# A selective scan's drive product shared by three engines, and a delta rule's products evacuated by ScalarE

## The diff under test

In the text stage ScalarE copies the B row from PSUM to SBUF. VectorE multiplies two of the three blocks of `du` by B; GpSimd multiplies the third, one state ahead, into an SBUF buffer of two, and ScalarE copies that product into `drive`. TensorE adds the reads of a state one step later than before, two blocks ahead of the next B and C rows and the third behind them.

In the delta stage ScalarE evacuates key and query part of a chunk with one copy, unmasked. VectorE masks the query part of a whole run with two products: of run 0 before the first solve, of run 1 after the second. VectorE's solve of run 0 waits for its systems alone. The moving operand of chunk c+2 is copied just ahead of the evacuation of chunk c.

```diff
@@ text, GpSimd
+                def last_drive(l, n):
+                    at = l * STATES + n + 1
+                    pool.wait_ge(b_ready, at)
+                    if n >= 2:
+                        pool.wait_ge(part_placed, at - 2)
+                    nc.gpsimd.tensor_tensor(part_drive[:, n % 2, :], du[:, LAST, :], b_row[:, n % 2, :], ALU.mult).then_inc(part_made, 1)
+
                 for l in range(LAYERS):
+                    pool.wait_ge(du_ready, l + 1)
+                    last_drive(l, 0)
                     for n in range(STATES):
                         at = l * STATES + n + 1
+                        if n + 1 < STATES:
+                            last_drive(l, n + 1)
                         pool.wait_ge(scanned, at + 2)
@@ text, VectorE
-                        own.announce(nc.vector.tensor_tensor(drive, du[:, :, :], wide(bank[:, BN, :]), ALU.mult), driven, at)
+                        dve.wait_ge(b_ready, at)
+                        own.announce(nc.vector.tensor_tensor(drive[:, 0:LAST, :], du[:, 0:LAST, :], wide(bank[:, BN, :], LAST), ALU.mult), driven, at)
+                        dve.wait_ge(part_placed, at)
@@ text, ScalarE
+                    def copy_b(n):
+                        act.wait_ge(b_psum, l * STATES + n + 1)
+                        nc.scalar.activation(b_row[:, n % 2, :], bank[:, BN, :], ACT.Copy).then_inc(b_ready, 1)
+                    def place_last(n):
+                        act.wait_ge(part_made, l * STATES + n + 1)
+                        act.wait_ge(scanned, l * STATES + n + 2)
+                        nc.scalar.activation(drive[:, LAST, :], part_drive[:, n % 2, :], ACT.Copy).then_inc(part_placed, 1)
+                    copy_b(0)
+                    decays(0)
+                    for n in range(STATES):
+                        place_last(n)
+                        copy_c(n)
+                        if n + 1 < STATES:
+                            copy_b(n + 1)
+                            decays(n + 1)
@@ text, TensorE
                     for n in range(STATES):
+                        if n > 1:
+                            add_read(n - 2, range(LAST))
                         if n + 1 < STATES:
                             b_and_c(n + 1)
-                        if n > 0:
-                            add_read(n - 1)
-                    add_read(STATES - 1)
+                        if n > 1:
+                            add_read(n - 2, (LAST,))
+                    for n in (STATES - 2, STATES - 1):
+                        add_read(n, range(FT))
@@ delta, VectorE
-                def dot_rows(c):
-                    dve.wait_ge(dot_psum[c % 2], c // 2 + 1)
-                    nc.vector.tensor_copy(k_dot[:, :, c, :], dots(c % 2)[:, :, 0:CK])
-                    nc.vector.tensor_tensor(reads[:, :, c, :], dots(c % 2)[:, :, CK:], upto[:, :].unsqueeze(1).to_broadcast([CB, STREAMS, CK]),
-                                            ALU.mult).then_inc(dot_taken[c % 2], 1)
+                def mask_reads(run):
+                    dots_taken(dve, run)
+                    n = RUN_AT[run + 1] - RUN_AT[run]
+                    for half in range(2):
+                        some = reads[:, part(half), of_run(run), :]
+                        ins = nc.vector.tensor_tensor(some, some, upto[:, :].unsqueeze(1).unsqueeze(1).to_broadcast([CB, B, n, CK]), ALU.mult)
+                        ins.then_inc(masked, 1)
...
-                for c in range(NC):
-                    dot_rows(c)
-                dve.wait_ge(a_in[0], 16 * GH)
+                mask_reads(0)
                 solve(0)
                 for c in range(3):
                     key(c)
-                dve.wait_ge(a_in[1], 16 * GH)
                 solve(1)
+                mask_reads(1)
@@ delta, ScalarE
+                for c in range(2):
+                    copy(moving[:, c], kq[:, :, c, :]).then_inc(moving_ready[c], 1)
                 for c in range(NC):
-                    if c >= 2:
-                        act.wait_ge(dot_psum[c % 2], c // 2)
-                    copy(moving[:, c % 2], kq[:, :, c, :]).then_inc(moving_ready[c % 2], 1)
+                    act.wait_ge(dot_psum[c % 2], c // 2 + 1)
+                    if c + 2 < NC:
+                        copy(moving[:, c % 2], kq[:, :, c + 2, :]).then_inc(moving_ready[c % 2], 1)
+                    copy(dot_rows[:, :, :, c, :].rearrange("p w n j -> p n w j"), dots(c % 2).rearrange("p n (w j) -> p n w j", w=2)).then_inc(dot_taken[c % 2], 1)
```

More of the change, by code:

```diff
@@ L416, in text_embedding, with wide @@
          xz_taken, conv_ready, u_ready, xd_psum, xd_ready, dt_psum, e_ready,
-         decay_ready, scanned, c_ready, bc_psum, stack_ready, read_ready, read_free, y_ready, out_psum, x_ready,
-         dve_own, act_own, square_ready, root_ready, a_log_ready, z_ready, w_ready, ln_ready, capped, driven) = m.sems(*(
+         decay_ready, scanned, c_ready, b_psum, bc_psum, stack_ready, read_ready, read_free, y_ready, out_psum, x_ready,
+         dve_own, act_own, square_ready, root_ready, a_log_ready, z_ready, w_ready, ln_ready, capped, driven,
+         du_ready, b_ready, part_made, part_placed) = m.sems(*(
             "performer_in padding xn_ready xnT_psum xnT_ready xz_psum "
             "xz_taken conv_ready u_ready xd_psum xd_ready dt_psum e_ready "
-            "decay_ready scanned c_ready bc_psum stack_ready read_ready read_free y_ready out_psum x_ready "
-            "dve_own act_own square_ready root_ready a_log_ready z_ready w_ready ln_ready capped driven").split())
+            "decay_ready scanned c_ready b_psum bc_psum stack_ready read_ready read_free y_ready out_psum x_ready "
+            "dve_own act_own square_ready root_ready a_log_ready z_ready w_ready ln_ready capped driven "
+            "du_ready b_ready part_made part_placed").split())
         drive = bank[:, DRIVE:DRIVE + FT, :]
-        def wide(ap):
-            return ap.rearrange("p (o n) -> p o n", o=1).to_broadcast([P, FT, TXT])
+        LAST = FT - 1
+        b_row, part_drive = raw_delta, lost
+        def wide(ap, blocks=FT):
+            return ap.rearrange("p (o n) -> p o n", o=1).to_broadcast([P, blocks, TXT])
         with nc.Block() as block:
@@ L507, in _ @@
                     dve.wait_ge(u_ready, l * FT + FT)
-                    own.step(nc.vector.tensor_tensor(du[:, :, :], delta[:, :, :], u[:, :, :], ALU.mult))
+                    own.announce(nc.vector.tensor_tensor(du[:, :, :], delta[:, :, :], u[:, :, :], ALU.mult), du_ready, l + 1)
                     for n in range(STATES):
@@ L562, in _, with decays @@
                     act.wait_ge(capped, l + 1)
-                    for n in range(STATES):
+                    def decays(n):
                         act.wait_ge(scanned, l * STATES + n + 1)
@@ L568, in _, with copy_c @@
                         ins.then_inc(decay_ready, 1)
+                    def copy_b(n):
+                        act.wait_ge(b_psum, l * STATES + n + 1)
+                        nc.scalar.activation(b_row[:, n % 2, :], bank[:, BN, :], ACT.Copy).then_inc(b_ready, 1)
+                    def copy_c(n):
                         act.wait_ge(bc_psum, l * STATES + n + 1)
@@ L606, in b_and_c @@
                             pe.wait_ge(driven, at)
-                        nc.tensor.matmul(bank[:, BN, :], words.pick16[:, n, :], stack[:, :], start=True, stop=True)
+                            pe.wait_ge(b_ready, at)
+                        nc.tensor.matmul(bank[:, BN, :], words.pick16[:, n, :], stack[:, :], start=True, stop=True).then_inc(b_psum, 1)
                         if n > 0:
@@ L610, in b_and_c, with add_read @@
                         nc.tensor.matmul(bank[:, CN, :], words.pick16[:, STATES + n, :], stack[:, :], start=True, stop=True).then_inc(bc_psum, 1)
-                    def add_read(n):
+                    def add_read(n, blocks):
                         pe.wait_ge(read_ready, l * STATES + n + 3)
-                        for f in range(FT):
+                        for f in blocks:
                             ins = nc.tensor.matmul(bank[:, Y + f, :], ident[:, :], read[:, n % 2, f, :], start=(n == 0), stop=(n == STATES - 1))
-                        ins.then_inc(read_free, 1)
+                        if LAST in blocks:
+                            ins.then_inc(read_free, 1)
                     b_and_c(0)
                     for n in range(STATES):
+                        if n > 1:
+                            add_read(n - 2, range(LAST))
                         if n + 1 < STATES:
                             b_and_c(n + 1)
-                        if n > 0:
-                            add_read(n - 1)
-                    add_read(STATES - 1)
+                        if n > 1:
+                            add_read(n - 2, (LAST,))
+                    for n in (STATES - 2, STATES - 1):
+                        add_read(n, range(FT))
                     pe.wait_ge(y_ready, l + 1)
@@ L630, in _ @@
                     ins.then_inc(out_psum, 1)
```

(84 more changed lines are left out.)

## The computation

```python
def _selective_scan(u, delta, A, Bm, Cm, D):      # 2 layers, 384 channels, 16 states, 512 tokens
    deltaA = exp(delta[..., None] * A)
    dBu = delta[..., None] * Bm[:, :, None, :] * u[..., None]
    h = associative_scan(comb, (deltaA, dBu), axis=1)     # h = deltaA * h + dBu
    return einsum('bldn,bln->bld', h, Cm) + u * D

def delta_rule_chunkwise(q, k, v, beta):          # chunks
    A = tril(einsum('bhncd,bhnmd->bhncm', kbc, kc), -1)
    T = solve_triangular(I + A, I, lower=True)
    u, w = T @ vc, T @ kbc
    def step(S, inp):
        u_t = u_i - w_i @ S
        attn_i = tril(einsum('bhcd,bhmd->bhcm', q_i, k_i))
        o_i = q_i @ S + attn_i @ u_t
        S = S + einsum('bhcd,bhce->bhde', k_i, u_t)
```

## Where the time went without the edit

| | us |
|---|---|
| median of 3 runs | 2328.84 |
| profiled execution, its own time | 2331.74 |
| its span | 2330.0 |
| VectorE drive product (L513), 32 times | 1.762 each |
| VectorE scan (L516), 32 times | 3.352 each |
| GpSimd read product (L448), 32 times | 3.438 each |
| drive products from first to last start | 350.4 to 573.3 |
| delta stage, evacuations (L2469) from first to last start | 1807.9 to 1847.7 |
| delta stage, VectorE's fill of the inverses | 1799.4 to 1807.8 |
| PE busy in the delta stretch 1799 to 1848, of 49.0 | 38.46 |
| VectorE busy in the delta stretch 1848 to 1887, of 39.0 | 35.97 |
| granted TensorE clock in both of these stretches | 0.50 |

### Profiler output for the unedited kernel

How to read it: one execution, slowest core, us unless ns; L and a number is a source line. 1 busy time by engine, 2 the same in 40 slices (tenths; PEclk the granted TensorE clock), 3 DMA queues, 4 the chain that set the end, 5 groups by cost and what they waited for, 6 DMA issues and landing times. The chain is left out here.

```text
span 2330.0 us, 49563 instructions
## 1 busy us (share of the span) xinstructions
PE 1777.5 (76%) x19286; PEld 1376.8 (59%) x19287; DVE 1274.7 (55%) x2702; ACT 883.9 (38%) x1819; POOL 406.1 (17%) x404
## 2 busy tenths in 40 slices
PE   8999956656788857999984099984884669962895
PEld 8999922312576634344444099973564569962794
DVE  6565559589455466777735022224886665543232
ACT  6555535254000033677762033324441224411341
POOL 0000005326000020000001612221000445503121
PEclk9999968879799978899995599997787555575898
DMA  5110000000000015112106211114110230024112
GB/s 173 35 31 19 1 13 0 0 1 0 1 0 0 0 33 130 26 44 49 38 4 249 68 45 51 51 40 107 17 29 6 68 69 0 2 70 189 43 50 91
DMA packets 115081, 107.30 MB, mean 46 GB/s; under 512 B 53091, under 2 KB 104352, under 8 KB 114338
## 3 DMA queue, kind: packets, MB, share of 16 engines
q1 hardware_dynamic: 107970, 92.18, 14.4%
q0 software_dynamic: 6720, 13.80, 1.8%
q10 hardware_dynamic: 288, 0.00, 0.0%
HBM read 78.78 MB, written 34.67 MB: 49 GB/s over the span
## 5 line engine op out<-in xcount | busy, mean ns | idle before, releaser
L374 PE MATMUL img_out<-img_w,img_feat 128*128 128x192 f32 x1728 | 284.8, 329 | 12.5 <-ACT img_feat L352 9.2
L374 PEld LDWEIGHTS img_out<-img_w,img_feat 128*128 128x128 f32 x1728 | 284.3, 192 | 12.4 <-ACT img_feat L352 8.8
L1271 DVE TENSOR_REDUCE att_peak<-att_bank 128x1 f32<-128x512 f32 x240 | 153.2, 683 | 40.1 <-PE att_bank L1378 38.7
L1325 ACT ACTIVATE att_probs<-att_bank 128x512 f32<-128x512 f32 x240 | 132.1, 611 | 71.2 <-PE att_bank L1390 71.0
L297 DVE SCALAR_TENSOR_TENSOR img_rest<-img_x,img_back,img_whole 128x1024 f32<-128x1024 f32 x60 | 77.0, 1283 | 119.9 <-ACT img_whole L339 119.9
L448 POOL TENSOR_TENSOR txt_read<-txt_state,txt_c_row 128x1536 f32<-128x1536 f32 x32 | 110.0, 3437 | 167.5 <-DVE txt_state L516 167.5
L1378 PE MATMUL att_bank<-values_k,values_q 96*128 96x512 bf16 x480 | 122.9, 321 | 9.4 <-DVEq L1264 6.4
L615 PE MATMUL txt_bank<-txt_read,all_ident 128*128 128x512 f32 x192 | 103.5, 681 | 32.5 <-POOL txt_read L448 32.4
L1390 PE MATMUL att_bank<-values_q,values_k 99*128 99x512 bf16 x480 | 114.3, 304 | 1.9 <-ACT att_probs L1325 1.0
L516 DVE TENSOR_TENSOR_SCAN txt_state<-txt_decay,txt_bank 128x1536 f32<-128x1536 f32 x32 | 107.3, 3352 | 1.1
L1876 PE MATMUL moe_slots_bank<-moe_w,moe_slots_hT 128*128 x576 | 101.8, 327 | 0.7 <-DVE moe_slots_y L1812 0.7
(11 more groups left out here) (431 smaller groups left out, 4015.2 us busy)
## 6 DMA issues: line engine op xcount, KB each, us to landing
moe_w<-in_moe_w SPq DMA_DIRECT2D x16, 576.0 KB
ffn_w<-in_ffn_w SPq DMA_DIRECT2D x16, 576.0 KB
qk_rows<-qk_parts SPq DMA_DIRECT2D x8, 720.0 KB, 6.2
values_q<-qk_rows SPq DMA_DIRECT2D x72, 80.0 KB, 2.8
values_k<-qk_rows SPq DMA_DIRECT2D x72, 80.0 KB, 3.1
img_x<-in_x SPq DMA_DIRECT2D x20, 256.0 KB, 2.9
moe_x_rows<-in_moe_blank SPq DMA_DIRECT2D x1, 4632.0 KB, 17.0
moe_slots_x<-moe_x_rows SPq DMA_DIRECT2D x48, 96.5 KB, 1.9
```

Of the source, the lines that this page charges most:

```text
L374: ins = nc.tensor.matmul(out[:, t, 0:C], feat[:, g % RING, part, t * P:(t + 1) * P], w[:, k, :], start=(k == 0), stop=(k == KTILES - 1))
L1271: ring.take(nc.vector.tensor_reduce(peak[:, j, s, 0:1], bank[:, slot, :], AX.X, ALU.max))
L1325: ring.take(nc.scalar.activation(probs[:, m % KEEP, j, 0:UNIT], bank[:, slot, :], ACT.Exp, scale=float(D) ** -0.5))
```

## On the chip

The kernel now needs 0.94% less time.

The kernel after takes 2307.44 us in the median of 11 runs, against 2325.90 us for the kernel before in as many. The two medians differ by 18.5 us; the ratio estimated from the runs is 0.9906, with a 95% interval of 0.9884 to 0.9928. One run after, at 2611.65 us and a granted clock of 0.677 (0.829 to 0.840 in the others), is left out of the ratio. The profiled execution has a span of 2305.5 us, 24.5 less than before.

A forecast was written before the change was run, and what follows sets the result against it. The prediction took both changed places to lie on the single core's serial path, VectorE setting the text step. Text 13 us plus delta 12 us made 25 us: 2304 us, range 2294 to 2316.

The forecast's parts named there:

- text term: Text scan loop: some 0.5 us over 30 steps, 15 us, less 1 us at each layer's start: 13 us gained.
- delta term: Delta stage: earlier dots and first solve, less masking and GpSimd beside the solve, bring the first carry 12 us sooner.
- VectorE sets the text step: Text scan loop: VectorE's product falls from 1.76 to about 1.19 us, its step from 5.18 to 4.62 us.
- GpSimd ends level with VectorE: Text scan loop: GpSimd's 512 more columns take 1.16 us; 3.44 + 1.16 + gaps = 4.7 us a step.
- 1 us lost at each layer's start: Text stage: the chain B row, copy, GpSimd product, placing is longer, costing 1 us at the start of each layer.
- The failed term: Delta stage: run 0's systems land about 11 us after completion: 5.6 store, 2.9 issues, an estimated 2 to 3.
- masking: Delta stage: masking the reads adds about 3 us before the first carry.
- GpSimd beside the first solve: Delta stage: GpSimd's running beside the solve adds perhaps 2 us.
- run 0 complete: Delta stage: dots begin some 8 us earlier at 1.0 us a chunk, and run 0 is complete near 1820.
- The feared way to the slow side: GpSimd contention stretches each VectorE product and scan 0.3 us, dots slow to 1.3 us a chunk: 2332 us; no own chance.

## Looking back

### Why the prediction was right, and what of it was not

The main cause of the gain is VectorE's shorter step in the text scan: 5.18 us before, 4.65 after, 30 times. With the text part alone the kernel took 2314.18 us, ratio 0.9936, 14.9 us less than before; with the delta part alone 2320.03 us, ratio 0.9966, 7.9 us less; each of the two gains is known to about 5 us. Together they make the 22 us of the whole (ratio 0.9906). The forecast was 25 us, 2304 us for a median of 2307.44. That the total came so near is in part luck: its text term was a little too small and its delta term 5 us too large.

- VectorE sets the text step, and a product of two of three blocks shortens it to 4.62 us: right. The product took 1.23 us (1.19 forecast), and the step is 1.23 + 3.35 + 0.07 = 4.65.
- GpSimd ends level with VectorE, at 4.7 us: right. Its product for the third block took 1.27 us (1.16 forecast), it has no idle time in the loop, and with VectorE's product cut to half its columns the step only fell to 4.63 us.
- 1 us lost at each layer's start: right in size. Before, the scan started 1.8 us behind the first drive product (350.4, 352.2), after 2.75 us behind (346.4, 349.1). The longer chain was not all of it: GpSimd's product was done at 347.7, and the placing started at 348.5, when ScalarE's decays ended, which had begun behind the B copy and a table load of 1.28 us.
- The text sum of 13 us was somewhat small. The forecast took its own 5.18 less 4.62, 0.56 us a step, as 0.5. With the measured 0.53, 30 steps are 16 us, less 1.9 at the two starts makes 14. The text part alone measured 14.9 (10 to 20). In the traces the text stage from its first drive product to its end was 17.8 us shorter, of which the way to the next shared stage gave back 2.7; the 3.8 us beyond the 14 lie outside the steps, and no run assigns them.
- The forecast counted on VectorE never waiting for TensorE's B row and gave no word to the new order of the sums. The new order is what keeps it true: TensorE now adds two blocks of an older state (1.98 us) before VectorE's product releases the B row, and the third behind the next B row. With the old order put back, all else changed, the kernel took 2320.14 us (ratio 0.9951), the steps alternated between 5.55 and 4.65 us, and VectorE waited 16.2 us for the last third in the two layers, against 3.0. The long steps were those whose three sums took 4.54 us at a granted clock of 0.62; at 1.00 they took 2.74 us and cost nothing. Before the change a step of 5.18 us, with VectorE busy throughout, hid the old order.
- The delta sum of 12 us was mis-sized; the stage became 7 us shorter. The failed term is the way through DRAM of the first half of the chunks (run 0), from the store's issue to the solve, taken as 11 us with 2 to 3 us for landing after the last issue. It was 15.4 us (1801.49 to 1816.88), 7.1 of them after the last issue: the fetch moved its 960 KB at about 120 GB/s for some 8 us, where the store ran at 225 to 350 GB/s. With half of each system fetched the solve began 4.7 us sooner, and the first carry 3.1 us. Most of this stood in the trace of the kernel before, where the same fetch ended some 14 us behind the store's issue, hidden behind the dot products of the later chunks. The other terms held: masking 3.3 us (3 forecast), GpSimd beside the first solve 2.0 us (2 forecast), run 0 complete 21.4 us behind the first dot product (20.8 forecast).
- The feared way to the slow side, contention stretching VectorE's text products and scans by 0.3 us each, did not come: drive products at 1228 to 1229 ns and scans at 3353 to 3355 ns, all 32 of each, beside a GpSimd without a pause in the loop. The 2332 us put on that way were loosely summed: 0.3 us on each product and scan are 18 us, and 0.3 us on a chunk 6 us over one run or 12 over both, which gives 2328 to 2334. The products of the first solve did stretch, from 17.9 to 19.9 us in all. That fits the Trainium skill, "GPSIMD Engine Reference", section "Specifications": GpSimd shares its SBUF interfaces with VectorE, and contention comes with VectorE instructions in a 2-port mode or with two SBUF inputs. The text drive and scan each take one input from PSUM; the solve's products take both from SBUF.

About 4 us of the 24.5 between the two profiled spans are not the change's: the first drive product started that much sooner also with the text part as before (345.8), at a higher granted clock ahead of it.

### What to carry to other kernels

When the engine that sets a step is relieved, look at what its old length hid: here TensorE's sums of 2.7 to 4.5 us in front of the next B row, which cost nothing at a step of 5.18 us and, with the old order, up to 0.9 us in every second step at 4.65. Size a transfer that gates the path from its own burst in the DMA activity, bytes over the rate it shows, and not from the issue times alone; look for that burst in the trace before, also where nothing waits for it yet. And when a stage is split so that its parts run side by side, count how much of the earlier start reaches the next shared point: of 12 us at the first solve 7 were left at the first carry.

### What the runs showed of the hardware that was not expected

- VectorE products with both inputs in SBUF and GpSimd products slow each other. Beside the two masking products (1801.54 to 1804.84, from the timeline of the kernel after) two key blocks took 1.53 and 1.85 us, and the third, started behind them at 1805.3, 0.61; TensorE waited 0.91 and 0.75 us for the first two. The 19 key blocks ahead of the masking took 0.61 us each, and so did those of the kernel before during the store to DRAM that runs here at the same time (1830.42 and 1831.28). Beside the first solve they took up to 0.81. Timeline of the kernel after, then the three blocks of its second line apart (min/median/max ns):

```profile
1800.77 0.61 POOL L2472 TENSOR_TENSOR delta_k_block<-l_kq,l_mask 96x256 f32<-96x256 f32 x1 [0.25 <-PE delta_bank L2663]
1801.96 3.92 POOL L2472 TENSOR_TENSOR delta_k_block<-l_kq,l_mask 96x256 f32<-96x256 f32 x3 [0.59 <-PE delta_bank L2663]
L2472 POOL TENSOR_TENSOR delta_k_block<-l_kq,l_mask x3: 605/1533/1852, 1802.0 to 1805.3; 96x256 f32<-96x256 f32 x3
```

- The fetch of the systems ran at less than half the store's rate with about the same bytes. With half of each system fetched, 960 packets and 0.50 MB fewer moved, so the fetch's packets have about 512 B; the store's other packets are larger (844 for about 1 MB). The Trainium skill, "DMA: Bandwidth & Descriptors", section "Why small descriptors are slow (HBM only)", names, as one of two fixed costs, an overhead of about 3 cycles for each packet of 32-byte beats. On 512 B, 16 beats, that is an estimated 19% more, against the factor of 2 measured; the rest is open: the two transfers also differ in direction, and no run here varied the size of the pieces.
- GpSimd's back-to-back products overlap in the trace's records: 1.27 us from 525.22 ends at 526.49, the next starts at 526.47, and a step of 4.65 us holds 3.44 + 1.27 = 4.71 us.
